# Softmax weights and shifts read from PSUM, far weights on VectorE, router mask by replacement, setup moved, and a new order of every engine's queue

**Profiler page.** One profiled execution on the slowest core, in us unless ns is written; L12 is line 12 of the kernel. 1 busy time (PEld: TensorE's weight loads), 2 busy tenths in 40 slices (PEclk: granted clock), 3 DMA queues, 4 the chain that ended last, 5 costly groups with the idle time before them and its releaser, 6 DMA issues. The chain is left out here.

```text
span 491.2 us, 13034 instructions
## 1 busy us (share of the span) xinstructions
PE 447.7 (91%) x4682; PEld 283.8 (58%) x4682; DVE 434.6 (88%) x1030; ACT 328.7 (67%) x651; POOL 373.9 (76%) x428
## 2 busy tenths in 40 slices
PE   8297798999999999999999999999999999989685
PEld 5143353557566574757566574757566574737573
DVE  2677989999999999999999999999999999898654
ACT  5456575777767776777767776777767776746574
POOL 6076989797969879796969879796969879796611
PEclk9679999999999999999999999999999999999999
DMA  6000548171544518062544417162544517071801
GB/s 253 1 16 2 126 70 176 18 161 20 134 77 107 104 56 156 24 156 33 142 68 107 105 57 153 27 154 34 141 69 109 103 44 152 17 169 26 178 17 31
DMA packets 54222, 44.13 MB, mean 90 GB/s; under 512 B 27248, under 2 KB 41488, under 8 KB 54032
## 3 DMA queue, kind: packets, MB, share of 16 engines
q1 hardware_dynamic: 54160, 43.32, 40.2%
HBM read 24.46 MB, written 18.85 MB: 88 GB/s over the span
## 5 line engine op out<-in xcount | busy, mean ns | idle before, releaser
L878 DVE SCALAR_TENSOR_TENSOR prod<-bank,par,k 128x1496 f32<-128x1496 f32 x80 | 140.6, 1760 | 5.3 <-ACT q L631 5.3
L1193 POOL TENSOR_TENSOR prod<-q,k 128x1496 f32<-128x1496 f32 x48 | 143.6, 3022 | 0.0
L1178 POOL TENSOR_TENSOR fprod<-q,k 128x374 f32<-128x374 f32 (+6 forms) x112 | 81.3, 763 | 55.2 <-ACT k L637 35.8
L377 PE MATMUL bank<-prod,ew 128*32 128x374 f32 x1024 | 88.6, 481 | 3.2 <-POOL prod L1193 3.1
L1230 POOL TENSOR_TENSOR acc<-acc,tmp 128x310 f32<-128x310 f32 (+4 forms) x80 | 54.2, 678 | 30.4 <-DVE tmp L937 27.5
L377 PEld LDWEIGHTS bank<-prod,ew 128*32 128x32 f32 x1024 | 29.2, 109 | 46.8 <-issue 42.1
L462 PE MATMUL bank<-x,par 128*128 128x374 f32 x128 | 48.7, 503 | 7.9 <-ACT gate L648 7.4
L485 PE MATMUL bank<-par,hid 128*128 128x128 f32 x384 | 50.5, 275 | 0.5 <-DVE h L956 0.4
L362 PE MATMUL bank<-xn,par 128*128 128x374 f32 x128 | 49.3, 491 | 0.7 <-ACT xn L626 0.7
L485 PEld LDWEIGHTS bank<-par,hid 128*128 128x128 f32 x384 | 47.5, 192 | 3.7 <-DVE h L956 0.5
L336 PE MATMUL bank<-xT,par 128*128 128x374 f32 x96 | 40.0, 499 | 4.2 <-ACT gate L648 2.3
(11 more groups left out here) (131 smaller groups left out, 955.8 us busy)
## 6 DMA issues: line engine op xcount, KB each, us to landing
band_scratch<-attn SPq DMA_DIRECT2D x16, 769.5 KB, 5.7
band<-band_scratch SPq DMA_DIRECT2D x64, 192.0 KB, 3.7
v<-v_scratch SPq DMA_DIRECT2D x32, 192.0 KB, 5.2
v_scratch<-vtok SPq DMA_DIRECT2D x16, 192.0 KB, 5.6
xT<-x_dram SPq DMA_DIRECT2D x16, 187.5 KB, 3.4
out_dram<-osb SPq DMA_DIRECT2D x16, 128.0 KB
par<-params_dram SPq DMA_DIRECT2D x1, 1691.5 KB, 7.0
out_dram<-osb SPq DMA_DIRECT2D x16, 59.0 KB
```

Source lines behind the costliest of these rows:

```text
L377: done = mm(home(f"s{c}")[32 * g:32 * g + 32, lo:N], ew[:, c * CW + j, :], src[:, j, lo:N], start=first or only, stop=last or only)
L878: v.scalar_tensor_tensor(bass.AP(prod[c][:, :, :].tensor, part * N, [[CW * N, 128], [PARTS * N, w], [1, N]]), home("q")[:, 0:N].unsqueeze( ...
L1178: last = g.tensor_tensor(fprod[:, i, o:N], q[q_.s][:, o:N], k[q_.s][:, KPAD:KPAD + N - o], ALU.mult)
L1193: g.tensor_tensor(bass.AP(prod[c][:, :, :].tensor, part * N, [[CW * N, 128], [PARTS * N, w], [1, N]]), q[q_.s][:, :].unsqueeze(1).broadcas ...
```

**Starting point.**

| | us |
|---|---|
| kernel, median of three runs | 493.74 |
| the profiled execution's own time | 493.53 |
| its span | 491.2 |
| TensorE busy | 447.7 (91%) |
| VectorE busy | 434.6 (88%) |
| GpSimd busy | 373.9 (76%) |
| ScalarE busy | 328.7 (67%) |
| q*k products on VectorE, 80 instructions | 140.6 |
| q*k products on GpSimd, 48 large instructions | 143.6 |
| granted TensorE clock, mean | 0.986 of full |

**Reference program.**

```python
z, f, o = tanh(conv(x)), sigmoid(conv(x)), sigmoid(conv(x))    # 374 rows, two taps
c = f * c + (1 - f) * z                                        # scan over the rows
h = o * c
y = layernorm(h)
q, k, v = y @ W_qkv + b                                        # 8 heads of 16
scores[o] = sum(q * k[j - off[o]] * (1 + scale_embed[o])) / 4 + bias[o]    # 39 offsets
attn = softmax(scores over o)
out = sum_o(attn[o] * v[j - off[o]]) * if_gain[head]
h = h + (out * sigmoid(y @ W_gate + b)) @ W_out + b_out
y = layernorm(h)
logits = y @ router.T                                          # 64 experts, the two largest are kept
p, idx = top_k(softmax(logits), 2)                             # at most 128 places in each expert
h = h + (gelu(y @ w1.T + b1) @ w2.T + b2) * sum(p where the expert has room)
```

**Modification.** Every operation that is touched in VectorE's part is in the first part below. `aside(name, at, width)` names columns 384 and up of a result's PSUM bank, which the result itself leaves unused. The row maxima, the reciprocal row sums, the means and variances of both norms and the router's reciprocal now lie there. `if_gain` is folded into the output weights once (`outg`). The far weights are one VectorE instruction. The router's mask comes from `match_replace` on the two largest logits and one `not_equal`. The tables `ew` and `bm` are built on GpSimd; the casts stand on VectorE behind the first shift.

```diff
+        SIDE = TT * 128
+
+        def aside(name, at_, width):
+            return home(name)[:, SIDE + at_:SIDE + at_ + width]
...
-                v.tensor_scalar(gain2[:, :], P("gain"), 0.5, None, ALU.mult)
-                v.tensor_scalar(se1[:, :], P("se"), 1.0, HD ** -0.5, ALU.add, ALU.mult).then_inc(setup_lin, 1)
-                dve.wait_ge(setup_lin, 1)
...
-                last.then_inc(setup_dve, 1)
-                dve.wait_ge(setup_dve, 1)
-                dve.wait_ge(pads_zero, 1)
+                v.tensor_scalar(outg[:, :], P("outw"), P("gain"), 0.5, ALU.mult, ALU.mult).then_inc(casts_ready, 1)
...
-                after(dve, rstd_ready, 2 * q_.b)
-                for t in range(TT):
-                    done = v.bn_aggr(stat[:, t, :], part[:, t, :])
+                for t in range(TT):
+                    done = v.bn_aggr(aside("ht", 2 * t, 2), part[:, t, :])
                 done.then_inc(stat_ready, 1)
 
             def shift_rows(q_):
                 dve.wait_ge(rstd_ready, 2 * (q_.b + 1))
                 after(dve, xrow_ready, q_.b)
-                v.scalar_tensor_tensor(shift[:, :], stat[:, :, 0], -1.0, rstd[:, :], ALU.mult, ALU.mult)\
+                means = aside("ht", 0, 2 * TT).rearrange("p (t k) -> p t k", k=2)[:, :, 0]
+                v.scalar_tensor_tensor(shift[:, :], means, -1.0, rstd[:, :], ALU.mult, ALU.mult)\
                     .then_inc(shift_ready, 1)
+                if is_first(q_):
+                    setup()
 
...
             def score_max(q_):
-                dve.wait_ge(sa_ready[1], q_.b + 1)
-                after(dve, sub_ready, q_.b)
-                v.tensor_reduce(mx[:, :], sc[:, :, :], AX.X, ALU.max).then_inc(mx_ready, 1)
+                dve.wait_ge(sa_ready[2], q_.b + 1)
+                v.tensor_reduce(aside("ts2", 0, TT * HEADS), sc[:, :, :], AX.X, ALU.max).then_inc(mx_ready, 1)
 
             def score_subtract(q_):
                 dve.wait_ge(mx_ready, q_.b + 1)
-                v.tensor_tensor(sc[:, :, :], sc[:, :, :], mx[:, :].unsqueeze(2).broadcast_to([128, TT * HEADS, NO]),
+                most = aside("ts2", 0, TT * HEADS)
+                v.tensor_tensor(sc[:, :, :], sc[:, :, :], most.unsqueeze(2).broadcast_to([128, TT * HEADS, NO]),
                                 ALU.subtract).then_inc(sub_ready, 1)
+
+            def far_attention(q_):
+
+                dve.wait_ge(rs_ready, q_.b + 1)
+                after(dve, rest_ready, q_.b)
+                half, rows = NFAR // 2, TT * HEADS
+                v.tensor_tensor(
+                    bass.AP(attnf[:, :, :].tensor, 0, [[TT * 2 * FH, 128], [half, rows], [1, half], [TT * FH, 2]]),
+                    bass.AP(ex[:, :, :].tensor, DENSE, [[rows * NO, 128], [NO, rows], [2, half], [1, 2]]),
+                    aside("ts2", rows, rows).unsqueeze(2).unsqueeze(3).broadcast_to([128, rows, half, 2]), ALU.mult)\
+                    .then_inc(attnf_ready, 1)
 
             def softmax_sum(q_):
                 dve.wait_ge(ex_ready, q_.b + 1)
                 v.tensor_reduce(sm[:, :], ex[:, :, :], AX.X, ALU.add).then_inc(sm_ready, 1)
 
             def softmax_rcp(q_):
-                dve.wait_ge(sm_ready, 2 * q_.b + 1)
-                after(dve, attnf_ready, q_.b)
-                v.reciprocal(rs[:, :], sm[:, :]).then_inc(sm_ready, 1)
-
-            def softmax_gain(q_):
-                dve.wait_ge(sm_ready, 2 * (q_.b + 1))
-                rs3 = rs[:, :].rearrange("p (t h) -> p t h", h=HEADS)
-                v.tensor_tensor(rs3, rs3, gain2[:, :].unsqueeze(1).broadcast_to([128, TT, HEADS]), ALU.mult)\
-                    .then_inc(rs_ready, 1)
+                dve.wait_ge(sm_ready, q_.b + 1)
+                v.reciprocal(aside("ts2", TT * HEADS, TT * HEADS), sm[:, :]).then_inc(rs_ready, 1)
 
             def softmax_out(q_):
                 dve.wait_ge(rs_ready, q_.b + 1)
                 after(dve, band_out[q_.s], 16 * q_.g)
-                rs3 = rs[:, :].rearrange("p (t h) -> p t h", h=HEADS)
+                rs3 = aside("ts2", TT * HEADS, TT * HEADS).rearrange("p (t h) -> p t h", h=HEADS)
...
-                v.scalar_tensor_tensor(shift2[:, :], stat2[:, :, 0], -1.0, rstd2[:, :], ALU.mult, ALU.mult)\
+                means = aside("op", 0, 2 * TT).rearrange("p (t k) -> p t k", k=2)[:, :, 0]
+                v.scalar_tensor_tensor(shift2[:, :], means, -1.0, rstd2[:, :], ALU.mult, ALU.mult)\
                     .then_inc(shift2_ready, 1)
...
             def route_picks(q_):
+
                 dve.wait_ge(m8_ready, q_.b + 1)
-                for t in range(TT):
-                    last = v.max_index(i8[:, t, :], m8[:, t, :], lg[:, t, :])
-                last.then_inc(i8_ready, 1)
-
-            pairs_at, hit_at = TT * EXPERTS, TT * EXPERTS + 8
-
-            def route_number(q_):
-                dve.wait_ge(i8_ready, q_.b + 1)
-                idf = home("lg")[:, pairs_at:pairs_at + TT * TOPK].rearrange("p (t k) -> p t k", k=TOPK)
-                v.tensor_copy(idf, i8[:, :, 0:TOPK]).then_inc(hits_ready, 1)
-
-            def route_hits(q_):
-                dve.wait_ge(hits_ready, 2 * q_.b + 1)
-                iota = P("iota").unsqueeze(1).broadcast_to([128, TT, EXPERTS])
-                idf = home("lg")[:, pairs_at:pairs_at + TT * TOPK].rearrange("p (t k) -> p t k", k=TOPK)
-                eq0 = home("lg")[:, hit_at:hit_at + TT * EXPERTS].rearrange("p (t e) -> p t e", e=EXPERTS)
-                v.tensor_tensor(eq0, iota, idf[:, :, 0:1].broadcast_to([128, TT, EXPERTS]), ALU.is_equal)
-                v.tensor_tensor(eq1[:, :, :], iota, idf[:, :, 1:2].broadcast_to([128, TT, EXPERTS]), ALU.is_equal)\
-                    .then_inc(hits_ready, 1)
+                v.tensor_copy(top[:, :, 0:TOPK], m8[:, :, 0:TOPK]).then_inc(top_ready, 1)
+                dve.wait_ge(top_ready, q_.b + 1)
+                for t in range(TT):
+                    at_ = hit_at + t * hit_width
+                    last = v.match_replace(home("lg")[:, at_:at_ + hit_width], top[:, t, :], lg[:, t, 0:hit_width], TAKEN)
+                last.then_inc(hits_ready, 1)
 
             def route_mask(q_):
-                dve.wait_ge(hits_ready, 2 * (q_.b + 1))
+                dve.wait_ge(hits_ready, q_.b + 1)
                 after(dve, pos_mm, q_.b)
                 after(dve, kept2_ready, q_.b)
-                eq0 = home("lg")[:, hit_at:hit_at + TT * EXPERTS].rearrange("p (t e) -> p t e", e=EXPERTS)
-                v.tensor_tensor(msk[:, :, :], eq0, eq1[:, :, :], ALU.add).then_inc(msk_ready, 1)
+                taken = home("lg")[:, hit_at:hit_at + TT * hit_width].rearrange("p (t e) -> p t e", e=hit_width)
+                v.tensor_tensor(msk[:, :, :], taken[:, :, 0:EXPERTS], lg[:, :, 0:EXPERTS], ALU.not_equal)\
+                    .then_inc(msk_ready, 1)
 
...
                 dve.wait_ge(smr_ready, 2 * q_.b + 1)
-                v.reciprocal(rcr[:, :], smr[:, :]).then_inc(smr_ready, 1)
                 dve.wait_ge(gs_ready, q_.b + 1)
+                once = aside("pos", 0, TT)
+                v.reciprocal(once, smr[:, :]).then_inc(smr_ready, 1)
                 dve.wait_ge(smr_ready, 2 * (q_.b + 1))
-                v.tensor_tensor(gt[:, :], gs[:, :], rcr[:, :], ALU.mult).then_inc(gt_ready, 1)
+                v.tensor_tensor(gt[:, :], gs[:, :], once, ALU.mult).then_inc(gt_ready, 1)
...
+            pool.wait_ge(par_in, 32)
+            g.tensor_scalar(se1[:, :], P("se"), 1.0, HD ** -0.5, ALU.add, ALU.mult).then_inc(setup_step, 1)
+            pool.wait_ge(setup_step, 1)
+            for first, end, steps in ((0, CH * CW, CW // CG), (CH * CW, NO, LSTEPS)):
+                for r in range(steps):
+                    n = (end - first - r + steps - 1) // steps
+                    o, at_ = first + r, r * (CG // steps) * 32
+                    g.tensor_tensor(bass.AP(ew[:, :, :].tensor, o * 32, [[NO * 32, 128], [steps * 32, n], [1, 32]]),
+                                    bass.AP(se1[:, :].tensor, o, [[NO, 128], [steps, n], [0, 32]]),
...
+            last.then_inc(tables_ready, 1)
```

The queues of all five engines have a new order, and `HOME` and the lists of `freed` follow it. The depth of the pipeline stays at 16 + 5 turns. VectorE's order before and after:

```diff
- products(a2, 0, 2); route_mask(a5); products(a2, 0, 1); recur_in(a0); residual(a4); products(a2, 0, 0); stats2(a4);
- far_value(a3, 0); stats1(a1); products(a2, 1, 0); shift_rows(a1); keep(a5); far_value(a3, 1); far_value(a3, 2);
- take_room(a5); score_add(a2, 2); weight_sum(a5); shift2_rows(a4); recur(a0); far_value(a3, 3); gate_sum(a5);
- score_add(a2, 0); score_add(a2, 1); far_value(a3, 4); score_max(a2); far_value(a3, 5); gate_weight(a5);
- score_subtract(a2); add_b2(a5); products(a1, 0, 3); finish(a5); softmax_sum(a2); route_max(a4); softmax_rcp(a2);
- route_picks(a4); softmax_gain(a2); route_number(a4); softmax_out(a2); recur_out(a0); attention_sum(a3);
- route_hits(a4); attention_gate(a3);
+ products(a3, 0, 2); route_picks(a5); recur_in(a1); route_mask(a5); shift_rows(a2); recur(a1); far_value(a4, 1);
+ score_add(a3, 0); far_value(a4, 2); score_add(a3, 1); score_add(a3, 2); far_value(a4, 3); far_value(a4, 4);
```

(257 more changed lines are left out.)

293 lines of the change are left out of this document (99 added, 194 removed).

**Estimate beforehand.** TensorE, holding about 27.0 us of work in each 27.6 us turn, was taken as the bound, so only its idle 0.6 us could return. From 493.7 us, 5 for the turns and 3.5 for the fill gave 485 us, range 477 to 495.

**Effect.** New time over old: 0.9539, so faster.

The changed kernel takes 471.26 us (median of four runs, 468.25 to 474.07) against 493.96 us: 0.9539 of the time, interval 0.9514 to 0.9565, so 22.7 us less. The profiled execution is its fastest, 468.25 us with a span of 466.4 us.

The account below looks back on a forecast made before the run.

Parts of the forecast that it names:

- The change leaves TensorE's work as it is: Steady turn: TensorE's work, about 27.0 us of each 27.6 us turn, was expected to stay unchanged.
- at most 0.6 us a turn: Steady turn: only TensorE's idle time, 0.6 us of a 27.6 us turn, could come back.
- I count 0.35, since a new order has waits of its own.: Steady turn: 0.35 us of TensorE's idle 0.6 us comes back, 5 us over 14 full turns.
- VectorE loses about 1.9 us per turn.: VectorE's steady turn: removed operations and shorter waits, less the added operations, leave about 1.9 us less per turn.
- The softmax multiply: VectorE's weights' multiply: 1.69 us in the steady turn, 0.7 us less if a PSUM operand frees it of GpSimd.
- the two shifts: Two VectorE operations in the turn: about 0.4 us saved in both alike by operands in PSUM.
- the 1.0 us put down for it: VectorE's added work per turn: three replacements, the copy and the far weights, about 1.0 us.
- 1.8 us by the prediction: VectorE's removed work: three index searches, value loads, cast, one comparison, the addition's share and gain, about 1.8 us.
- The fill: 3.5 us counted: Kernel start: tables on GpSimd let first products start earlier; two convolutions a turn later lose some; net 3.5 us.
- The drain was left as it was: Kernel end: no change in time was counted for the drain.
- The rival: New chain between engines: TensorE waits 0.4 us more per turn, drain 5 us longer, near 500 us; slower given 0.17.

**Why the prediction was wrong.**

**The outcome.** 485 us was predicted, 477 to 495; 471.26 us was measured. The direction was right and the fill nearly so, the size of the change in the turn was not. The main cause is the turn, 26.11 us instead of 27.60, over some 13 full turns: about 19 of the 24.8 us by which the profiled spans differ. TensorE sets the new turn. It lost its waits, and the 32-column matmuls that it did in six blocks a turn now stand in three: each break between such blocks had cost 0.24 us inside its busy time.

**What failed: "The change leaves TensorE's work as it is", so "at most 0.6 us a turn" could come back.** TensorE was counted busy for 27.0 us of each turn, and that was taken for work that no order can shorten. It holds for the old order only. With ScalarE's table load one place earlier and VectorE relieved of the index search, the old order ran without a stop on TensorE, and its turn was 26.97 us: the waits were worth 0.63 us, as counted. In the new order the same matmuls take 26.11 us, 0.86 us less again, and the prediction had put this at nothing.

**What the count had left out.** Before, the score matmuls with weights of 32 columns stood in four pieces with others between them, now they stand in one. Four extra matmuls with 128 columns, put between the score pieces of the changed kernel, made a turn 0.98 us longer than the same four ahead of the block: 0.24 us for each break, so three fewer are worth 0.73 us. The traces bear this out. From start to start, the blocks of 32-column matmuls, together with the groups that stand just ahead of one in either kernel, take 14.20 us a turn before and 13.46 us after, 0.74 us less. Another 0.15 us is in the eight matmuls of the first feed-forward layer. They take 2.72 us in the old order, with the wait in front or without it, and 2.57 us in the new one; why was not isolated. From the kernel before to the changed one, that is 0.58 us of visible wait, 0.74 and 0.15, or 1.47 of 1.49 us. The Trainium skill, page "TensorEngine Tiling (Array Packing)", section "Key Properties", says that changing the tiling mode drains TensorE. By that rule the pieces should cost time inside busy stretches, and the runs agree; the price of 0.24 us is theirs.

**"I count 0.35, since a new order has waits of its own."** Of the 0.6 us this kept back 0.25 us a turn for new waits. The new order had none on TensorE in the steady turns: four more matmuls of 0.52 us in all added 0.53 us to the turn and 8.8 us to the time, so TensorE alone sets it.

**"VectorE loses about 1.9 us per turn."** It lost 0.9 us (busy share times turn: 26.5 to 25.6). The softmax multiply fell from 1.69 to 0.98 us in the steady turn and the two shifts from 0.384 and 0.304 to 0.15 us each, as counted. But the replacement path costs more than the 1.0 us put down for it: three replacements with their value loads 0.93 us, a copy of six numbers 0.42 us, the far weights 0.40 us. And what was taken out, 1.8 us by the prediction, is 1.55 us by the means of the groups (three searches with their value loads 0.83, the cast 0.17, a comparison 0.34, the gain 0.21), as the new mask takes as long as the old addition, 0.35 us. The miss did no harm to the sum, as VectorE still fits.

**What made the new order possible.** The order was treated as a small matter beside the operations. In the runs neither gains alone. The old order with VectorE relieved of 1.5 us a turn by a shorter router mask took 493.37 us, a turn of 27.60 as before; with the PSUM operands themselves the old order was not run. The new order with all the old operations took 573.08 us, part of it at a lower granted clock. The new order with only the PSUM operands put back into ordinary tiles took 508.17 us: its softmax multiply starts just behind a GpSimd product of 2.8 us and then takes 3.06 us instead of 0.98. The order places that multiply where only a PSUM operand can stand. The Trainium skill, page "SBUF — State Buffer", section "SBUF: two separate sides", states that a VectorE operation with two SBUF inputs (both in ordinary tiles) and a GpSimd operation that reads SBUF take a shared port in turn, each for its whole instruction. The 3.06 us agrees, and so does the unchanged 0.98 us with one input in PSUM.

**Why the old turn did not yield to one cure.** The three runs fit a ring: TensorE's own run, then ScalarE's band copy, table load of 1.28 us and two tanh, one read by TensorE and one through VectorE. Swapping the two tanh took away the visible wait and left 494.03 us, a turn of 27.53. The table load one place earlier gave a turn of 27.24 us and 491.92 us; with VectorE relieved as well 26.97 us and 488.22 us. That is the best seen here without the new order, and the breaks in the 32-column blocks were still in it.

**The fill: 3.5 us counted, 4.3 us measured up to the sixth scan.** With the tables on GpSimd the first statistics are through at 14.46 us instead of 20.04, and TensorE's longest stop in the fill falls from 8.2 to 3.7 us. The drain was left as it was; it gained about 1 us at most.

**The other side.** The rival, a new chain between engines such as scores in one block, with more waiting and a time near 500 us, did not come about in the changed kernel. With the scores joined in the old order, and a matmul that VectorE needs placed behind them, it did: VectorE waited 1.8 us for it in each turn, and the kernel took 511.46 us.

**What to carry to other kernels.**

Busy TensorE time is not work: lay the same matmuls of two schedules side by side from start to start, and keep matmuls of one tile width together. Before costing operations one by one, ask which places in the order they open; a multiply with one operand in PSUM can stand beside a long GpSimd instruction, and one with two in SBUF cannot. A wait at the end of a ring moves when its last link is cut, so cut the longest link that all of its branches share, and relieve the next engine in the same run.

**What the runs showed of the hardware.**

- Leaving a block of 32-column float32 matmuls for one 128-column bf16 matmul and coming back costs 0.24 us on top of both, all of it shown as busy.
- A copy of six float32 numbers from one SBUF tile to another took 0.17 us at its shortest and 0.46 us in the median of the changed kernel's 16, with GpSimd at work in the steady turns; a cast of six numbers into PSUM took 0.167 us on average before. What holds the copy was not isolated.
- In the new order with the old operations the granted clock was 0.90 to 0.93 in steady stretches of 50 us. Behind TensorE's stop of 2.73 us two matmul records took 1.61 us instead of 0.79, and the granted clock in that stretch was 0.50, the lower of its two levels, 1.2 instead of 2.4 GHz. In the run with ordinary tiles, where TensorE's longest stop in the steady turns was 1.32 us, it stayed at 1.00. The Trainium skill, page "TensorE: Matmul & The Clock Gate", section "Part 1: The HAM clock gate (the "warmup" mystery)", says that inactivity throttles the array to 1.2 GHz; these rows agree.

The stretch behind that stop (columns: stretch, its length, busy us and count of PE, PEld, DVE, ACT and POOL, granted clock, DMA share, GB/s):

```profile
244.10:246.00 1.90, 1.87 (x3) 1.18 (x4) 1.90 (x2) 0.34 (x1) 1.90 (x1) 0.50 0.00 0
```
